# Score tiles split from 512 columns on, reciprocals without a self-signal, and new engine sequences in a two-layer network

**Profiler page.** One profiled execution on the slowest core, in us unless ns is written; L12 is line 12 of the kernel. 1 busy time (PEld: TensorE's weight loads), 2 busy tenths in 40 slices (PEclk: granted clock), 3 DMA queues, 4 the chain that ended last, 5 costly groups with the idle time before them and its releaser, 6 DMA issues. The chain is left out here.

```text
span 1760.4 us, 34074 instructions
## 1 busy us (share of the span) xinstructions
PE 1526.5 (87%) x9680; PEld 897.9 (51%) x9680; DVE 1390.9 (79%) x4427; ACT 1164.6 (66%) x2401; POOL 563.4 (32%) x1240
## 2 busy tenths in 40 slices
PE   5699999989958879999649984999999999999987
PEld 3344555559734434666415542555555555555554
DVE  4688888832364656888489988999999999999981
ACT  3177777756316222333369974999999999999963
POOL 2056664426463520000013221223332333233330
PEclk9599999999868998999859996999999999999988
DMA  6601110031311210000421120122212221222000
GB/s 161 193 27 38 33 37 23 19 112 38 99 44 72 90 61 0 0 0 0 98 50 45 41 61 18 44 61 60 53 38 60 60 58 33 60 60 61 13 25 13
DMA packets 59330, 90.73 MB, mean 52 GB/s; under 512 B 12609, under 2 KB 30787, under 8 KB 59140
## 3 DMA queue, kind: packets, MB, share of 16 engines
q1 hardware_dynamic: 57157, 85.17, 18.1%
q0 software_dynamic: 2048, 4.20, 0.8%
HBM read 55.77 MB, written 25.03 MB: 46 GB/s over the span
## 5 line engine op out<-in xcount | busy, mean ns | idle before, releaser
L1672 PE MATMUL a_ps_o<-a_kT,a_v 128*65 128x512 f32 (+3 forms) x768 | 293.7, 492 | 11.5 <-DVE g_x L2090 10.3
L1626 PE MATMUL a_ps_s<-a_k,a_q 64*128 64x128 f32 (+6 forms) x960 | 207.4, 494 | 55.6 <-DVE a_sc L1959 46.8
L1654 PE MATMUL a_ps_t<-g_ident,a_sc 128*128 128x128 f32 x1152 | 227.7, 281 | 1.6 <-ACT a_short L1844 1.6
L1844 ACT ACTIVATE a_short<-a_sc,a_cutoff 128x128 bf16<-128x128 f32 (+7 forms) x256 | 182.6, 762 | 54.0 <-DVE a_cutoff L2069 54.0
L1959 DVE TENSOR_SCALAR_CACHE_REDUCE a_sc<-a_ps_s,g_search 128x1024 f32<-128x1024 f32 (+7 forms) x256 | 206.6, 808 | 13.2 <-PE a_ps_s L1628 13.0
L752 DVE TENSOR_REDUCE a_top<-a_ps_row 128x1 f32<-128x512 f32 (+3 forms) x384 | 196.3, 553 | 25.5 <-PE a_ps_row L590 20.4
L1969 DVE SCALAR_TENSOR_TENSOR a_below<-a_sc,a_centre,a_side 128x640 f32<-128x640 f32 (+7 forms) x256 | 208.2, 815 | 9.6 <-POOL a_centre L1773 8.5
L1834 ACT ACTIVATE a_trash<-a_sc,a_search 128x1024 bf16<-128x1024 f32 (+7 forms) x256 | 195.6, 766 | 29.9 <-DVE a_sc L1959 28.8
L1656 PE MATMUL a_ps_t<-a_minus,a_short 128*128 128x128 bf16 x1152 | 213.2, 221 | 0.0
L716 ACT ACTIVATE a_prob<-a_ps_col 128x1024 f32<-128x1024 f32 (+7 forms) x256 | 159.3, 650 | 72.6 <-PE a_ps_col L603 69.5
L1853 ACT ACTIVATE a_kT<-a_ps_t 128x512 f32<-128x512 f32 x288 | 169.9, 590 | 51.6 <-PE a_ps_t L1656 50.9
(11 more groups left out here) (284 smaller groups left out, 3042.6 us busy)
## 6 DMA issues: line engine op xcount, KB each, us to landing
a_q<-q1turned SPq DMA_DIRECT2D x64, 256.0 KB, 4.4
a_k<-k1turned SPq DMA_DIRECT2D x64, 256.0 KB, 4.9
a_v<-g_v SPq DMA_DIRECT2D x32, 260.0 KB, 5.0
q1turned<-p_full SPq DMA_DIRECT2D x32, 256.0 KB, 2.0
stack<-p_parts SPq DMA_DIRECT2D x12, 256.0 KB, 3.9
stack<-ls_parts SPq DMA_DIRECT2D x12, 256.0 KB, 3.8
le_q<-stack SPq DMA_DIRECT2D x32, 96.0 KB, 2.2
le_k<-stack SPq DMA_DIRECT2D x32, 96.0 KB, 2.2
```

Source lines behind the costliest of these rows:

```text
L1626: pe.matmul(ps_s[:, j % 2, b, 0:half], q[rows, a.p, i * P:width], k[rows, a.p, b * half:(b + 1) * half], start=True, stop=True)
L1654: pe.matmul(out, sc[:, a.slot, OFF[i] + c * P:OFF[i] + (c + 1) * P], g.ident[:, :], is_transpose=True, start=True, stop=False)
L1672: m = pe.matmul(ps_o[0:VW1, lo // HALF, (lo % HALF) * P:CH], v[:, a.p, c, :], kT[:, (a.p + x) % 2, at * P:to * P], start=(c == 0), stop=(c ...
L1844: act.activation(short[:, cols(i)], sc[:, a.slot, cols(i)], ACT.Relu, scale=-STEEP, bias=cutoff[:, a.p, i:i + 1]).then_inc(gated, 1)
```

**Starting point.**

- median of three runs: 1762.7 us (1762.61 to 1765.76)
- the profiled execution's own time: 1762.38 us
- its span in the profile: 1760.4 us
- busy over the span: TensorE 1526.5 us (87%), VectorE 1390.9 (79%), ScalarE 1164.6 (66%), GpSimd 563.4 (32%)
- attention of layer 1: about the last 880 us of the span
- a repair of one head in it: 1055 to 1077 us

**Reference program.**

```python
def _L1_attn_ref(x, Wq, Wk, Wv, Wo):         # 16 query heads, 4 key heads, 64 wide
    q, k, v = ...                            # (B, heads, S, 64), q and k with rope
    scores = jnp.einsum('bhqd,bhkd->bhqk', q, k) / np.sqrt(DHEAD)
    scores = jnp.where(causal_mask[None, None], NEG_INF, scores)
    topk_vals, _ = jax.lax.top_k(scores, TOP_K)            # TOP_K = 64
    threshold = topk_vals[..., -1:]
    scores = jnp.where(scores < threshold, NEG_INF, scores)
    weights = jax.nn.softmax(scores, axis=-1)
    out = jnp.einsum('bhqk,bhkd->bhqd', weights, v)
    return out.transpose(0, 2, 1, 3).reshape(B, S, Q_HEADS * DHEAD) @ Wo.T
```

**Change tried.** Score tiles of 256 and 384 columns are made by one matmul into one bank; before, they were halved over two row groups of TensorE and two banks. The reciprocals lose the step in which VectorE signals itself and waits for all that it has issued (`here`). The order of marks changes, and so does the order of steps of all four engines.

```diff
-        MARKS = [4, 1, 7, 2, 0, 5, 3, 6]
+        MARKS = [6, 7, 2, 1, 3, 5, 4, 0]
...
         def parts(i):
-            banks = 2 if i else 1
+            banks = 2 if i >= HALF - 1 else 1
             return banks, (i + 1) * P // banks
...
-                def here():
-
-                    dve.sem_inc(step, 1)
-                    made[0] += 1
-                    after(made[0])
-
...
                     dve.wait_ge(proj_ready, a.m * TB + hi)
-                    here()
                     lane[a.m, "share"] = did(dve.reciprocal(rec[:, lo:hi], projected[PROJ[lo][0]][:, 0:hi - lo, P]))
```

More of the change, by code:

```diff
@@ L1693, in section @@
                         pe.wait_ge(table_in, 16 * 6)
+                    scores(late[0], 3)
+                    project(late[4], 0)
+                    project(late[4], 1)
+                    project(late[4], 2)
+                    project(late[4], 3)
+                    scores(late[0], 4)
+                    project(late[4], 4)
+                    project(late[4], 5)
+                    turn(late[3], 0)
+                    scores(late[0], 5)
+                    turn(late[3], 1)
+                    project(late[4], 6)
+                    project(late[4], 7)
+                    scores(late[0], 6)
+                    scores(late[0], 7)
+                    turn(late[3], 2)
                     turn(late[3], 3)
-                    scores(late[0], 7)
+                    weigh(late[3], 0)
+                    weigh(late[3], 1)
+                    scores(late[-1], 0)
+                    weigh(late[3], 2)
                     turn(late[3], 4)
+                    turn(late[3], 5)
                     weigh(late[3], 3)
-                    turn(late[3], 5)
+                    turn(late[3], 6)
+                    turn(late[3], 7)
                     weigh(late[3], 4)
-                    turn(late[3], 6)
+                    scores(late[-1], 1)
                     weigh(late[3], 5)
-                    turn(late[3], 7)
+                    turn(late[3], 8)
                     weigh(late[3], 6)
-                    turn(late[3], 8)
                     weigh(late[3], 7)
@@ L1707, in section @@
                     flag_rows(late[2])
[L1708 to L1715, removed]
-                    scores(late[-1], 2)
[L1717 to L1728, removed]
+                    scores(late[-1], 2)
                 pe.wait_ge(mask_in, 16)
@@ L1807, in section @@
                         pool.wait_ge(table_in, 16 * 6)
-                    seed(late[-1])
                     move(late[0])
@@ L1811, in section @@
                     place(late[1])
+                    seed(late[-1])
                     after(made[0])
@@ L1865, in section @@
                     late = heads(n, i4, h)
[L1866 to L1879, removed]
                     gate(late[3], 3)
-                    count(late[1], 1, 6)
-                    count(late[0], 0, 0)
                     gate(late[3], 5)
                     gate(late[3], 4)
+                    gate(late[3], 7)
                     weights(late[3], 0)
-                    count(late[0], 0, 1)
-                    count(late[1], 1, 7)
-                    gate(late[3], 7)
                     gate(late[3], 6)
                     weights(late[3], 1)
+                    count(late[0], 0, 0)
+                    count(late[0], 0, 1)
                     count(late[0], 0, 2)
@@ L1894, in section @@
                     count(late[0], 0, 4)
+                    weights(late[3], 3)
                     count(late[0], 0, 5)
-                    weights(late[3], 3)
                     count(late[0], 0, 6)
+                    count(late[0], 0, 7)
                     weights(late[3], 4)
-                    count(late[0], 0, 7)
+                    weights(late[3], 5)
+                    count(late[0], 1, 0)
+                    count(late[0], 1, 1)
+                    weights(late[3], 6)
+                    count(late[0], 1, 2)
+                    count(late[0], 1, 3)
+                    weights(late[3], 7)
+                    weights(late[3], 8)
+                    count(late[0], 1, 4)
+                    count(late[0], 1, 5)
+                    count(late[0], 1, 6)
+                    copy_out(late[3])
+                    count(late[0], 1, 7)
+                    gate(late[2], 0)
+                    gate(late[2], 1)
+                    gate(late[2], 2)
                 sections(act, section, True)
@@ L2105, in section @@
                         did(dve.tensor_scalar(least[:, 0:NARROWEST], least[:, 0:NARROWEST], TINY, None, ALU.add))
-                    sort(late[1], 1, 1)
-                    sort(late[2], 2, 3)
-                    sort(late[1], 0, 0)
-                    mark(late[1], 3)
-                    sort(late[2], 5, 2)
-                    mark(late[1], 6)
-                    sort(late[2], 5, 3)
+                    sort(late[2], 7, 3)
+                    keep_scores(late[0], 6)
+                    keep_scores(late[0], 7)
@@ new lines, in section @@
+                    sort(late[2], 1, 1)
+                    sort(late[1], 6, 1)
+                    mark(late[1], 2)
+                    sort(late[2], 6, 3)
+                    sort(late[2], 1, 2)
+                    mark(late[1], 1)
+                    sort(late[2], 3, 2)
+                    mark(late[1], 3)
+                    sort(late[2], 3, 3)
+                    mark(late[1], 5)
+                    mark(late[1], 4)
+                    sort(late[1], 5, 0)
+                    sort(late[2], 0, 2)
@@ L2113, in section @@
+                    sort(late[1], 1, 0)
+                    mark(late[1], 0)
+                    sort(late[1], 5, 1)
+                    sort(late[1], 3, 0)
                     sort(late[1], 4, 0)
                     pick(late[2])
-                    sort(late[1], 1, 2)
+                    weakest(late[2])
+                    pick_sum(late[2])
+                    sort(late[1], 4, 1)
                     sort(late[1], 7, 0)
-                    pick_sum(late[2])
-                    sort(late[1], 6, 0)
+                    sort(late[1], 2, 0)
@@ L2119, in section @@
+                    pick_check(late[2])
+                    sort(late[1], 7, 1)
+                    keep_scores(late[-1], 0)
+                    keep_scores(late[-1], 1)
+                    flags(late[2])
                     turn_key(late[2])
-                    pick_check(late[2])
-                    sort(late[1], 2, 0)
-                    sort(late[1], 4, 1)
+                    sort(late[1], 4, 2)
                     put_key(late[2])
-                    flags(late[2])
-                    sort(late[1], 3, 0)
@@ L2126, in section @@
-                    sort(late[1], 6, 1)
+                    sort(late[1], 3, 1)
                     judge(late[2])
                     cut_off(late[2])
-                    sort(late[1], 5, 0)
-                    keep_scores(late[-1], 0)
-                    sort(late[1], 5, 1)
+                    sort(late[1], 0, 0)
+                    keep_scores(late[-1], 2)
+                    keep_scores(late[-1], 3)
+                    sort(late[1], 5, 2)
+                    shares(late[3], 0)
+                    sort(late[1], 4, 3)
@@ L2132, in section @@
+                    leave(late[3], 0)
                     sort(late[1], 2, 1)
-                    shares(late[3], 0)
-                    sort(late[1], 7, 1)
                     sort(late[1], 6, 2)
-                    weakest(late[1])
-                    sort(late[1], 4, 2)
+                    sort(late[1], 5, 3)
+                    sort(late[1], 0, 1)
                     shares(late[3], 1)
-                    leave(late[3], 0)
-                    keep_scores(late[-1], 1)
-                    sort(late[1], 0, 1)
@@ L2142, in section @@
-                    keep_scores(late[-1], 2)
+                    keep_scores(late[-1], 4)
+                    mark(late[0], 6)
+                    sort(late[1], 2, 2)
+                    keep_scores(late[-1], 5)
+                    shares(late[3], 2)
                     leave(late[3], 1)
-                    sort(late[1], 3, 1)
-                    shares(late[3], 2)
-                    sort(late[1], 3, 2)
+                    sort(late[0], 6, 0)
                     leave(late[3], 2)
-                    keep_scores(late[-1], 3)
@@ L2149, in section @@
[L2149 to L2153, removed]
-                    mark(late[0], 7)
[L2155 to L2166, removed]
+                    sort(late[1], 2, 3)
+                    sort(late[1], 7, 2)
+                    mark(late[0], 7)
                     after(made[0])
```

**Estimate beforehand.** VectorE was taken to set the pace of layer 1's attention. Removed drains gain 11 to 14 us, a last head some 4 us later counts against: net about 9 us, 1754 us, range 1743 to 1766 with 8 chances in 10.

**Outcome.** Slower: a run takes 0.67% more time than it did.

The kernel after takes 1776.6 us (median of five runs, 1772.4 to 1777.1) against 1764.1 us before: a ratio of 1.0067, 95% interval 1.0052 to 1.0082. It is slower by about 12 us, where 9 us of gain were forecast. The profiled execution has a span of 1774.8 us, against 1760.4.

What follows compares the result with a forecast made beforehand.

Steps and rivals of the forecast that it cites:

- What bounds the stage: Layer 1 attention, steady part: VectorE, busy 99.03 of 100 us, sets the pace; only shortening its stream shortens the stage.
- What the new order does to VectorE: VectorE's stream in layer 1 attention: arithmetic stays the same, instruction for instruction; only drains go, 0.35 to 0.45 us of 25.
- The drains: VectorE waits behind preceding instructions, about 0.12 us each: 3 or 4 go per section, 11 to 14 us over some 31.
- TensorE's price for the unsplit tiles: 256- and 384-column scores on TensorE: 0.2 to 0.5 us more per head, partly paid back, fitting into its idle 1.5 us.
- The tail: End of layer 1 attention: the last head leaves some 4 us later; VectorE does not bound the last 60 us.
- The way to a slower end: VectorE waits 0.5 us per head for a late score or projection, plus the longer tail: 1768 us; slower had chance 0.19.

**Why the prediction was wrong.**

**What bounds the stage: right.** VectorE sets the pace of the steady part. Putting the split of the small tiles back took 2 us in 100 off TensorE and left the section at 25.41 us; putting 0.8 us of idle time into VectorE's order alone lengthened the section from 24.98 to 25.76 us.

**What the new order does to VectorE: wrong, and this is the cause of the slower kernel.** The prediction said that the arithmetic stays the same and that what changes are drains. It counted dependences between instructions and put the branch on the flag at nothing. Ahead of this branch VectorE's queue waits for two of its own results, the flag and the key (the threshold), and then loads the flag into a register. From the end of the key to the first instruction behind the branch it is 0.82 us in the steady sections of every kernel of this study, whatever is put there. Before, 0.94 us of independent sorts (0.79 and 0.15 us) stood in that time and just filled it; the new order leaves one MAX8 of 0.17 us, and VectorE idles for 0.72 us per section. With a single sort moved behind the key in the kernel after, the section went from 25.42 to 24.90 us, the time from 1776.6 to 1759.6 us and its ratio to the kernel before from 1.0067 to 0.9983. With the two sorts moved out from there in the kernel before, the section went from 24.98 to 25.76 us and the time from 1762.1 to 1792.8 us, some 4 us of it in five sections in which TensorE's clock fell. Both directions show the same cause. With the branch filled but for 0.15 us, all else that the change does was worth about 3 us (0 to 6), where 9 were forecast.

**The drains: right in number, and about right in size.** The prediction said that a drain, the wait of an instruction until the one ahead of it has ended, costs about 0.12 us and that the new order keeps four of about seven. With only the self-signal taken out of the kernel before, the reciprocals start 0.12, 0.25 and 0.37 us earlier in their section. Positive gaps of 0.03 to 0.04 us between VectorE's instructions, the sign of a drain, number seven in a section before and four after: the leave behind the last share, and marks 1, 3 and 7 behind a sort of their tile. Without the idle 0.72 us the section after would be 24.70 us, 0.28 us below before, or 24.61 and 0.37 if the cutoff also started 0.09 us before the end of the instruction ahead, as independent ones do (estimates); the forecast had 0.35 to 0.45. The Trainium skill, page VectorE: DVE Perf Modes, section The DRAIN you can't avoid, says of eight copies in a row that a semaphore behind each costs nothing extra. Here a self-signal with the wait for it cost 0.12 us, and the measurement decides.

**A gain can be handed back within the section.** The removal of the self-signal alone was worth 0.09 us of its 0.37, since a 256-column mark (VectorE's instruction that readies a score tile for the sorts) then grew from 0.47 to 0.73 us while GpSimd ran an add over 128 elements. The Trainium skill, page SBUF — State Buffer, section Who interferes with whom, says that a VectorE instruction with two SBUF inputs contends with a GpSimd instruction that reads SBUF; the mark is of that kind, and the rows agree. In the kernel before the same mark takes 0.74 us where the add starts 0.06 us behind it, 0.54 where it starts 0.14 us ahead and 0.47 where it starts 0.32 us ahead. That is shown by how the two fall together; no run moved GpSimd's work alone. In the kernel after that mark takes 0.48 us, and the add lies elsewhere.

**TensorE's price for the unsplit tiles: right in size.** For making the 256- and 384-column tiles by one matmul, 0.2 to 0.5 us per head were forecast; it is 0.52 us (0.49 to 0.70 and 0.60 to 0.91 us), and the steady part hides it. Not foreseen was the section behind the repair, in which TensorE's clock is granted at 0.50 up to 1098 us and VectorE waits 4.5 us for TensorE. It takes 30.42 us against 26.75 before, and 28.15 with the split put back; with the branch filled instead it takes 29.61. These are single executions, and how long the clock stays low differs among them too.

**The tail: wrong.** 4 us more at the end were forecast, since the last head would leave later; from the last cutoff to the end of the span it is 31.4 us before and 31.0 after. Up to the first cutoff the stage did get 1.7 us longer.

**The way to a slower end that the prediction named** was a VectorE wait of 0.5 us per head for a late score or projection. The size came near the 0.72 us, but by luck, as the mechanism did not: VectorE waits for its own branch, and the steady sections of the kernel after hold no wait for a score.

**What to carry to other kernels.**

When an order of instructions is changed, look for each place where the engine's queue itself has to wait, a value loaded into a register or a branch, and measure from the last result that it needs to the first instruction behind it. In these kernels that time was the same whatever stood in it: 0.82 us behind the key where the key came last, and 0.75 to 0.76 us behind the flag where the flag came last, as in the kernel before. Work put between the two hid it, and on the engine that sets the pace what was not hidden was paid in every section. A releaser in the waits that had ended long before points to such a place.

**What the hardware showed that was not expected.**

The time from the key's end to the cutoff was 0.82 us in each of the kernels, with 0.94, 0.81, 0.17 or 0 us of sorts between them. A few sections of a kernel, at the start and towards the end of the stage, have 1.07 to 1.19 us instead, the repair and the last heads left aside. How the time divides between the semaphore, the load and the branch was not measured. The Trainium skill, page Advanced Engine Details and Errata, section Control Flow Timing, gives about 108 ns for a compare-and-branch, which no run here shows by itself. And where the mark and GpSimd's add meet, the profile shows no idle time: the mark's longer time counts as busy, and in the kernel without the self-signal VectorE's share even rose to 99.44 of 100 us, from 99.03. Last, with 0.76 us of idle time put into VectorE's section, TensorE's granted clock fell five times between 1106 and 1630 us (to a mean of 0.66 to 0.69 over 5 us), where it had stayed at 1.00 in the kernel before; five sections grew by some 0.8 to 1.0 us more.
